# Eight-head attention re-associated: tokens times output weight per pair of heads, probabilities normalised before they are transposed, one accumulation for all heads

## The diff under test

The output of a head is probabilities x tokens x folded weight. Before, the first product came first; now tokens x folded weight is computed first, for two heads at a time (`tokens_out`, 256 columns), rounded and split by ScalarE and VectorE, and then weighted with the probabilities (`weigh3`). All heads accumulate in one PSUM bank, which at the start receives the residual by a matmul with the identity. So the probabilities have to be normalised ahead: ScalarE writes the row sums beside the exponentials, VectorE inverts them, and GpSimd multiplies the probabilities before the transposes. The folded weights are split during the expert stage. In each round the scores of head h+1 stand ahead of the transposes of head h-1. The result lies channel by channel and not token by token, so two copies and two transposes stand between it and the layer norm, whose input is then read from PSUM.

```diff
+        YT_BANK, XSUM_BANK, F1_BANK, F_BANK, RES_BANK = (0, 3), (6, 5), (1, 2, 3, 4), 0, ACC_BANK
...
-            flat = xs[:, 1, :, :].rearrange("p c f -> p (c f)")
-            st.link(pool.tensor_tensor(xs_hi[:, :, :].rearrange("p c f -> p (c f)"), flat, zeros[:, :], ALU.add))
-            pool.tensor_tensor(xs_lo[:, :, :].rearrange("p c f -> p (c f)"), flat,
-                               xs_hi[:, :, :].rearrange("p c f -> p (c f)").bitcast(F32), ALU.subtract).then_inc(xs_split, 1)
             pool.wait_ge(loaded["wf2"], 16)
             pool.tensor_scalar(wf2h[:, :, :], wf2[:, :, :], 0.5, 0.0, ALU.mult, ALU.add)
             pool.tensor_scalar(fb2h[:, :], bcol(B_FB2), 0.5, 0.0, ALU.mult, ALU.add).then_inc(wf2_scaled, 1)
+            for h in range(HEADS):
+                pool.wait_ge(rr3_done, h + 1)
+                for c in range(NCH):
+                    i = pool.tensor_scalar(p3[:, h % 2, c, :], p3[:, h % 2, c, :], rr3[:, h, c:c + 1], 0.0, ALU.mult, ALU.add)
+                i.then_inc(pn3_done, 1)
...
             def turn3(h):
-                pe.wait_ge(exp3_done, NCH * (h + 1))
+                pe.wait_ge(pn3_done, h + 1)
                 if h >= 2:
                     pe.wait_ge(ptlo_done, h - 1)
...
-            def context3(h):
+            def tokens_out(u):
+                pe.wait_ge(mohi_done, u + 1)
+                pe.wait_ge(molo_done, u + 1)
+                if u == 0:
+                    pe.wait_ge(q3lo_done, 2)
+                elif u == 1:
+                    pe.wait_ge(q3lo_done, 3)
+                else:
+                    pe.wait_ge(u3lo_done, u - 1)
+                for k in range(NCH):
+                    outp = PS[:, U3_BANK[u % 2], T * k:T * k + T]
+                    at = slice(P * k, P * k + P)
+                    w_hi = mo_hi[:, 2 * u:2 * u + 2, :].rearrange("p h c -> p (h c)")
+                    w_lo = mo_lo[:, 2 * u:2 * u + 2, :].rearrange("p h c -> p (h c)")
+                    pe.matmul(outp, x_hi[:, 1, at], w_hi, start=(k == 0), stop=False)
+                    pe.matmul(outp, x_hi[:, 1, at], w_lo, start=False, stop=False)
+                    i = pe.matmul(outp, x_lo[:, 1, at], w_hi, start=False, stop=(k == NCH - 1))
+                i.then_inc(u3_ready, 1)
+            def weigh3(h):
+                u, s = divmod(h, 2)
+                pe.wait_ge(u3hi_done, u + 1)
                 pe.wait_ge(pthi_done, h + 1)
-                if h == 0:
-                    pe.wait_ge(wf_done, 1)
-                if h >= 2:
-                    pe.wait_ge(ctx3_done, h - 1)
-                outp = PS[:, CTX3_BANK[h % 2], 0:T]
-                for n, (l, k) in enumerate(((xs_hi, 0), (xs_hi, 1), (xs_lo, 0), (xs_lo, 1))):
-                    pe.matmul(outp, l[:, k, :], pt_hi[:, h % 2, k, :], start=(n == 0), stop=False)
+                outp = PS[:, ACC_BANK, 0:T]
+                for k in range(NCH):
+                    pe.matmul(outp, u_hi[:, u % 2, k, s, :], pt_hi[:, h % 2, k, :], start=False, stop=False)
+                pe.wait_ge(u3lo_done, u + 1)
+                for k in range(NCH):
+                    pe.matmul(outp, u_lo[:, u % 2, k, s, :], pt_hi[:, h % 2, k, :], start=False, stop=False)
                 pe.wait_ge(ptlo_done, h + 1)
                 for k in range(NCH):
-                    i = pe.matmul(outp, xs_hi[:, k, :], pt_lo[:, h % 2, k, :], start=False, stop=(k == NCH - 1))
-                i.then_inc(ctx3_ready, 1)
-            def out3(h):
-                pe.wait_ge(ctx3_done, h + 1)
-                if h == 1 or h >= 3:
-                    pe.wait_ge(out3_added, NCH * max(1, h - 1))
-                for c in range(NCH):
-                    i = pe.matmul(out3_place(h)[:, (C + 1) * c:(C + 1) * c + C + 1], ctx3[:, h % 2, P * c:P * c + P],
-                                  mo[:, h, :], start=True, stop=True)
-                i.then_inc(out3_ready, 1)
+                    i = pe.matmul(outp, u_hi[:, u % 2, k, s, :], pt_lo[:, h % 2, k, :], start=False,
+                                  stop=(h == HEADS - 1 and k == NCH - 1))
+                i.then_inc(pu3_ready, 1)
             pe.wait_ge(loaded["wf1"], 16)
             pe.matmul(PS[:, WF_BANK, :], in_s[:, S_LIFT:S_LIFT + P], wf1raw[:, :], start=True, stop=True).then_inc(wf_ready, 1)
-            keep_clock(8, PT3_BANK[1])
+            keep_clock(6, PT3_BANK[1])
             pe.wait_ge(b2_added, 1)
             pe.wait_ge(moe_added, NCH * E)
+            for c in range(NCH):
+                pe.matmul(PS[:, ACC_BANK, P * c:P * c + P], tok[:, c, :], ident, start=(c == 0), stop=False)
             transpose_tokens(2, xs[:, 1, :, :])
             keep_clock(2, PT3_BANK[1])
             pe.wait_ge(xhi_act, 2)
             pe.wait_ge(xhi_dve, 2)
+            pe.wait_ge(wf_done, 1)
             q3(0)
             q3(1)
             s3(0)
             s3(1)
+            tokens_out(0)
             q3(2)
-            for i in range(1, HEADS + 3):
-                if i <= HEADS:
-                    turn3(i - 1)
+            for i in range(1, HEADS + 2):
                 if i + 1 < HEADS:
                     s3(i + 1)
-                if i == 2:
-                    pe.wait_ge(xs_split, 1)
-                if HEADS <= i <= HEADS + 1:
-                    context3(i - 2)
-                if i >= 3:
-                    out3(i - 3)
-                if 2 <= i < HEADS:
-                    context3(i - 2)
+                if i < HEADS:
+                    turn3(i - 1)
+                if i % 2 == 0 and i // 2 < UNITS:
+                    tokens_out(i // 2)
+                if i >= 2:
+                    weigh3(i - 2)
+                if i == HEADS - 1:
+                    turn3(i)
                 if i == 3:
                     q3(3)
-            keep_clock(4, F1_BANK[0])
-            pe.wait_ge(out3_added, NCH * HEADS)
-            for c in range(NCH):
-                pe.matmul(PS[:, RES_BANK, P * c:P * c + P], tok[:, c, :], ident, start=(c == 0), stop=False)
+            for c in range(NCH):
+                pe.wait_ge(yt_done, c + 1)
+                pe.transpose(PS[:, YT_BANK[c], 0:P], yt[:, P * c:P * c + P], ident).then_inc(yt_ready, 1)
             keep_clock(5, F1_BANK[0])
             for c in range(NCH):
                 pe.wait_ge(psum_done, c + 1)
                 pe.matmul(PS[:, XSUM_BANK[c], 0:P // 2], centred[:, c, :], psum_s[:, c, :], start=True, stop=True).then_inc(xsum_ready, 1)
             for c in range(NCH):
                 pe.wait_ge(norm_done[3], c + 1)
-                i = pe.matmul(PS[:, RES_BANK, P * c:P * c + P], xf[:, c, :], ident, start=False, stop=(c == NCH - 1))
+                i = pe.matmul(PS[:, RES_BANK, P * c:P * c + P], xf[:, c, :], ident, start=(c == 0), stop=(c == NCH - 1))
             i.then_inc(res_ready, 1)
             pe.wait_ge(xsum_done, NCH)
...
                                    bias=bcol(B_B1 + HC * e + hc)).then_inc(gelu_done, 1)
+                if 1 <= e <= UNITS:
+                    act.wait_ge(m_copied, 3)
+                    act.activation(mo_hi[:, 2 * e - 2:2 * e, :], mo[:, 2 * e - 2:2 * e, 0:C], ACT.Identity).then_inc(mohi_done, 1)
                 if e == 5:
                     act.wait_ge(combt_ready, 1)
...
                     act.activation(p3[:, h % 2, c, :], s3_place(h, c), ACT.Exp, scale=-1.0,
-                                   bias=mn3[:, h, c:c + 1]).then_inc(exp3_done, 1)
+                                   bias=mn3[:, h, c:c + 1], accum_out=sum3[:, h, c:c + 1]).then_inc(exp3_done, 1)
             def high_probs(h):
                 act.wait_ge(pt3_ready, h + 1)
                 if h >= 2:
-                    act.wait_ge(ctx3_ready, h - 1)
+                    act.wait_ge(pu3_ready, h - 1)
                 act.activation(pt_hi[:, h % 2, :, :].rearrange("p k t -> p (k t)"), PS[:, PT3_BANK[h % 2], :],
                                ACT.Identity).then_inc(pthi_done, 1)
-            def copy_context(h):
-                act.wait_ge(ctx3_ready, h + 1)
-                if h >= 2:
-                    act.wait_ge(out3_ready, h - 1)
-                act.copy(ctx3[:, h % 2, :], PS[:, CTX3_BANK[h % 2], 0:T]).then_inc(ctx3_done, 1)
+            def high_tokens_out(u):
+                act.wait_ge(u3_ready, u + 1)
+                if u >= 2:
+                    act.wait_ge(pu3_ready, 2 * u - 2)
+                act.activation(u_hi[:, u % 2, :, :, :].rearrange("p k s c -> p (k s c)"), PS[:, U3_BANK[u % 2], :],
+                               ACT.Identity).then_inc(u3hi_done, 1)
             for s in range(2):
                 act.wait_ge(q3_ready, s + 1)
                 act.activation(q_hi[:, 0, s, :], q3_place(0, s), ACT.Identity).then_inc(q3hi_done, 1)
             round_queries(1)
             exps3(0)
-            for i in range(1, HEADS + 2):
+            for i in range(1, HEADS + 1):
                 if i < HEADS:
                     exps3(i)
-                if i <= HEADS:
-                    high_probs(i - 1)
-                if i >= 2:
```

(92 more changed lines are left out.)

## What the kernel has to compute

```python
# x: tokens after layer norm, (256 tokens, 128) per core; h = 8 heads, hd = 128
q = (x @ Wq.T + bq).reshape(b, s, h, hd)
k = (x @ Wk.T + bk).reshape(b, s, h, hd)
v = (x @ Wv.T + bv).reshape(b, s, h, hd)
scores = jnp.einsum('bqhd,bkhd->bhqk', q, k) / jnp.sqrt(jnp.float32(hd))
attn = jax.nn.softmax(scores, axis=-1)
ctx = jnp.einsum('bhqk,bkhd->bqhd', attn, v).reshape(b, s, h * hd)
return ctx @ Wo.T + bo
```

## Baseline

| | us |
|---|---|
| time, median of 3 (lowest, highest) | 93.05 (93.02, 93.21) |
| time of the profiled execution | 93.27 |
| its span on the slowest core (all cores 90.6 to 91.3) | 91.3 |
| TensorE matmuls busy | 84.7 (93%) |
| VectorE busy | 59.2 (65%) |
| ScalarE busy | 47.1 (52%) |
| GpSimd busy | 24.0 (26%) |
| chain that ended last: share of TensorE | 77% |

### Its profile

How to read it: one execution, slowest core, us unless ns; L and a number is a source line. 1 busy time by engine, 2 the same in 40 slices (tenths; PEclk the granted TensorE clock), 3 DMA queues, 4 the chain that set the end, 5 groups by cost and what they waited for, 6 DMA issues and landing times.

```text
span 91.3 us, 1894 instructions; the slowest of 8 cores (90.6 to 91.3 us)
## 1 busy us (share of the span) xinstructions
PE 84.7 (93%) x675; PEld 75.2 (82%) x675; DVE 59.2 (65%) x205; ACT 47.1 (52%) x113; POOL 24.0 (26%) x48
## 2 busy tenths in 40 slices
PE   5998986999998999999999999999999999999980
PEld 5896683888765987789999989889999998999870
DVE  4446351699647559694863546938698888689820
ACT  4130345347652438144964667436897767841650
POOL 6060089999993048000000000080000000000000
PEclk9999999999999999999999999999999999999999
DMA  2999999997000000000000000000000000000001
GB/s 31 226 219 255 296 288 324 334 338 259 20 0 0 0 11 4 0 0 0 0 7 0 0 0 0 0 0 7 0 0 0 0 4 0 7 0 0 0 0 57
DMA packets 2058, 6.14 MB, mean 67 GB/s; under 512 B 241, under 2 KB 1026, under 8 KB 1794
## 3 DMA queue, kind: packets, MB, share of 16 engines
q1 hardware_dynamic: 2048, 6.03, 22.5%
q10 hardware_dynamic: 2, 0.00, 0.0%
HBM read 5.90 MB, written 0.13 MB: 66 GB/s over the span
## 4 chain that ended last, share of the span: by engine, by line
PE 77%; DVE 9%; ACT 5%; DMA 4%; issue 3%; DVEq 0%; ACTq 0%
PE PS L660 8%; PE PS L391 5%; PE PS L744 4%; PE PS L733 4%; PE PS L756 4%; DMA in_a<-dram_a 4%; PE PS L443 3%; PE PS L479 3%; PE PS L492 3%; PE PS L457 2%; PE PS L644 2%; PE PS L747 2%; PE PS L645 2%; PE PS L649 2%; PE PS L719 2%
## 5 line engine op out<-in xcount | busy, mean ns | idle before, releaser
L391 PE MATMUL PS<-zeros 128*128 128x128 f32 x100 | 15.8, 305 | 1.1 <-POOL zeros L333 1.1
L391 PEld LDWEIGHTS PS<-zeros 128*128 128x128 f32 x100 | 14.4, 218 | 2.2 <-POOL zeros L333 1.1
L660 PE MATMUL PS<-w,hT 128*128 128x128 f32 x64 | 8.4, 278 | 0.0
L1218 DVE SCALAR_TENSOR_TENSOR tok<-PS,comb,tok 128x128 f32<-128x128 f32 x16 | 4.9, 347 | 5.3 <-PE PS L660 5.3
L660 PEld LDWEIGHTS PS<-w,hT 128*128 128x128 f32 x64 | 7.7, 192 | 0.5 <-issue 0.5
L923 ACT ACTIVATE hT<-PS,in_b 128x256 f32<-128x256 f32 x16 | 6.6, 470 | 3.0 <-PE PS L660 3.0
L949 ACT ACTIVATE p<-PS,mn 128x256 f32<-128x256 f32 x16 | 6.7, 475 | 1.1 <-DVE mn L1239 0.5
L374 POOL TENSOR_TENSOR w_hi<-w,zeros 128x256 fp32r<-128x256 f32 x8 | 5.9, 743 | 4.8 <-DVE xs L1127 4.8
L378 POOL TENSOR_TENSOR xs_hi<-xs,zeros 128x256 fp32r<-128x256 f32 x1 | 0.7, 730 | 23.4 <-DVE xs L1127 23.4
L355 POOL TENSOR_TENSOR wfold<-wraw 128x1143 f32<-128x1143 f32 x3 | 6.3, 2087 | 0.0
L375 POOL TENSOR_TENSOR w_lo<-w,w_hi 128x256 fp32r<-128x256 f32 x8 | 5.9, 739 | 0.6
(11 more groups left out here) (245 smaller groups left out, 208.7 us busy)
## 6 DMA issues: line engine op xcount, KB each, us to landing
w<-dram_w SPq DMA_DIRECT2D x2, 1024.0 KB, 14.4
wraw<-dram_wv SPq DMA_DIRECT2D x1, 576.0 KB, 6.6
woT<-dram_wo SPq DMA_DIRECT2D x1, 576.0 KB, 9.0
wraw<-dram_wq SPq DMA_DIRECT2D x1, 576.0 KB, 9.8
wraw<-dram_wk SPq DMA_DIRECT2D x1, 576.0 KB, 11.1
wf1raw<-dram_wf SPq DMA_DIRECT2D x1, 256.0 KB, 15.4
wf<-dram_wf SPq DMA_DIRECT2D x1, 256.0 KB, 15.5
in_b<-dram_b SPq DMA_DIRECT2D x1, 251.5 KB, 3.8
```

What stands on the lines that cost most here:

```text
L391: pe.matmul(PS[:, bank, 0:P], zeros[:, 0:P], zeros[:, 0:P], start=True, stop=True)
L660: i = pe.matmul(PS[:, bank, at:at + C], hT[:, e % 2, hc, P * c:P * c + P], w2[:, e, hc, :], start=(hc == 0), stop=(hc == HC - 1))
```

## On the chip

Run time went up by 0.68%.

| | before | after |
|---|---|---|
| time, median, us | 93.21 | 93.76 |
| ratio after / before, 95% interval | | 1.0068 (1.0048 to 1.0089) |
| profiled execution: time, us | 93.27 | 93.51 |
| spans of the cores, us | 90.6 to 91.3 | 91.2 to 91.7 |
| matmuls busy on the slowest core, us | 84.7 | 82.6 |

What follows compares the result with a forecast made beforehand. TensorE was taken to set the pace of the eight-head stage. TensorE work -0.7, tail -1.3, body waits +0.6 and last head +0.4 gave -1.0 us, so 92.05 us, range 91.1 to 93.2.

Steps and rivals of the forecast that it cites:

- the saving of TensorE's work: Eight-head stage: eight output projections removed (3.6 us), four pair products added (2.9 us), so TensorE saves 0.7 us.
- the wait at the last head: End of the eight-head stage: the last head's normalisation, rounding and remainder have little to hide behind; 0.4 us allowed.
- the old tail of 2.03 us: Before the change, 2.03 us pass between last context and statistics, in projection and head additions; 1.3 us of it saved.
- The new tail: Between last product and statistics: a half copy and a transpose, estimated at 0.7 us with handovers.
- Waits of 0.6 us in the body: Heads before the last: normalisation mostly hidden by scores issued ahead, VectorE and ScalarE near TensorE's period; 0.6 us allowed.
- GpSimd at 0.7 us a head: Normalising on GpSimd: about 0.7 us a head in two halves, from 627 ns for 512 columns.
- The strongest way to a slower kernel: Sums and normalising cost 0.3 us more a head, probability path replaces TensorE as bound: +2.4 us, 94.4 us; slower overall: 0.19.

## Afterwards

### Why the forecast missed: two projections taken off twice, and the last head's normalisation

The kernel became slower because the probabilities are now normalised between exponentials and transposes, and for the last of the eight heads that step stands on the path with no TensorE work left beside it. The stage meant here runs from the first query product of the eight-head attention to the statistics of the last layer norm, 23.03 us before and 23.57 us after. With the normalisation of the last head alone left out, the stage fell by 1.20 us and the kernel took 0.991 of the time before, where the changed kernel took 1.0068; with all eight left out it was 1.67 us and 0.990. So everything that the change adds apart from normalising left the kernel 1% faster, all of it by the shorter tail, and normalising, mostly that of one head, turned this into a loss of 0.7%.

The forecast was 92.05 us, 1.0 us less than before, and the kernel took about 0.63 us more. Two steps failed. The larger in size is the saving of TensorE's work, forecast at 0.7 us: up to the last weighted product there was none, but 0.14 us more work. The other is the wait at the last head, forecast at 0.4 us: the normalisation alone cost 1.20 us there.

Point by point:

- **TensorE saves 0.7 us, by eight output projections less and four pair products (tokens times the output weights of two heads) more: the first step that failed.** The prices were right: a projection cost 0.45 us and a pair product 0.71 us (forecast 0.72). The count was not. The forecast took off all eight projections, and then again the old tail of 2.03 us, from the end of the last weighted sum to the statistics. But the projections of the last two heads stood inside that tail: the trace of the kernel before has eight projection matmul records behind its last weighted sum, from 81.27 us on, and four belong to a head. Only six fall away ahead of it: 6 x 0.45 - 4 x 0.71 = -0.14 us, so the work grows by 0.14 us where 0.7 us less was forecast. In the kernel with no head normalised the last weighted product ended 21.18 us into the stage, against 21.09 us before, which fits.
- **The new tail, a copy and a transpose, forecast at 0.7 us: right.** It took 0.72 us from the last product to the statistics, where 1.94 us passed before (medians of the cores), a saving of 1.22 us.
- **Waits of 0.6 us in the body: right in size, if it is read as the price of normalising.** Normalising heads 0 to 6 cost 0.47 us, nearly all of it by the transposes of the third head, and those of the fourth to seventh next to nothing. There it is hidden because scores are issued ahead: with the transposes put ahead of the scores again, TensorE waited for GpSimd four times, 3.2 us in all, instead of once, and the stage grew by 2.27 us.
- **The wait at the last head, forecast at 0.4 us: the second step that failed.** The forecast had named what would have little to hide behind, but put the whole at a third of what the normalisation alone cost, 1.20 us. Exponentials, reciprocal, GpSimd, transposes, rounding and remainder of that head run one after another. Another 0.5 us of waiting stands behind the last rounding and remainder, with the normalisation and without it (the last twelve matmuls took 1.93 us in both kernels, 1.42 us elsewhere).
- **GpSimd at 0.7 us a head: too low.** Its two halves took 0.94 us. The estimate halved a 512-column operation of 627 ns, but one of 256 columns took 480 ns. With the last head on VectorE, in 0.62 us, the stage fell by 0.40 us. The Trainium skill, GPSIMD Engine Reference, section 3.1 (Elementwise), names software dispatch on GpSimd as a cost of each instruction and has it slower than VectorE for elementwise work; the 0.94 against 0.62 us agree with the direction.
- **Nothing was charged for the order of ScalarE's program.** The least values for the exponentials of the last head were there at 77.40 us and the exponentials started at 78.12, because the rounding of the last pair product stood ahead of them and waited for TensorE until 77.63. Moved behind them, the stage fell by 0.72 us and the kernel took 0.995 (0.991 to 0.9995) of the time before. The Trainium skill, PSUM — Partial Sum Buffer, section Engine vs sequencer instructions, states that ScalarE's queue is strictly first in, first out; the trace agrees, as exponentials that could start stood 0.72 us behind a rounding that at first could not.
- **The strongest way to a slower kernel was put in the wrong place.** It was to be a dearer probability path in every head (sums and normalising 0.3 us more a head, 2.4 us in all), with that path as the bound in place of TensorE. The row sums did cost 0.19 us a head on ScalarE, but leaving them out everywhere gave only 0.55 us. The loss came for the most part from one head.

Put together, for the stage: 0.14 us more work on TensorE, and 1.22 us less in the tail, make 1.08 us less; measured were 0.54 us more, so waits cost 1.62 us more than before, and not 1.0. Normalising, by the kernels without it, is 1.67 us, so it accounts for all of that to within 0.05 us. The exposed 0.5 us behind the last rounding are no loss against the kernel before, because that one waited about as long elsewhere: its chain has 0.66 us for the first transposes, which take 0.44 us later, and 0.71 us for the projection at 77.65 us, which takes 0.45 us elsewhere. Of the 1.54 us between the forecast for the stage and the measurement, 0.84 us are the count of the projections, 0.62 us the waits and 0.08 us the tail. The count is worked out from the program and the traces; no run put it to the test by itself.

The savings of single removals can't be added up: the late rounding (0.72), the last normalisation (1.20) and the row sums (0.55) shorten the same chain, and in the kernel without normalisation the last transposes already start as soon as TensorE is free. None of the kernels left out the single accumulation or the splitting of the folded weights, so their own shares stay open.

### What to carry to other kernels

When a step is moved into a software pipeline, price it apart for the body, against the busiest engine's period, and for the ends: here the normalisation cost almost nothing in four heads of the body, 0.47 us in the first rounds and 1.20 us in the last, where every link adds to the end, handovers included. In the last round, look at each engine's order too: whatever the end does not need soon goes behind what starts the last chain. And mark the point at which a sum passes from one engine's work to the tail, and list what the program has behind it: here two projections of 0.45 us each stood there, and taking them off on both sides was more than half of the forecast's error.

### What was not expected of the hardware

- In the trace, an exponential that also writes its row sum is followed by an instruction that reads the accumulator. With it, one exponential of 128x256 took 0.45 us to the next start; two without it took 0.71 us. That is 0.19 us for two, on an engine that had been 52% busy in the kernel before.
- On GpSimd, halving the columns did not halve the time: 627 ns for 128x512 (before, constant factor) and 480 ns for 128x256 (after, factor by partition). The factors differ too, so the fixed part isn't measured cleanly.
